# Rounding the turned short tile ahead of the exponentials, in a latent-attention kernel

### Which function is being tuned?

```python
q = (rms_norm(x @ wq_a.T) @ wq_b.T).reshape(b, s, 32, 192)     # 128 plain, 64 rotary
kv_c, k_pe = split(x @ wkv_a.T)                                 # 64 latent, 64 rotary
k_nope, v = split(rms_norm(kv_c) @ wkv_b.T)
scores = (q_nope . k_nope + rope(q_pe) . rope(k_pe)) * scale
probs = softmax(where(causal, scores, min))
x + (probs @ v) @ wo.T + (silu(x1) * x2) @ w3.T + b3
```

### Which lines change?

In each step ACT rounds the turned short tile of the step before first, ahead of both exponentials instead of behind them. And DVE forms the short rest ahead of the long rest instead of behind it. No instruction is added or removed, no buffer or semaphore changes, and the lists of PE, POOL and SP are the same.

```diff
@@ ScalarE, loop over s
                 w, u = s // WIN, s % WIN
+                if s >= 1:
+                    high_short(s - 1)
                 exp(s, LONG)
                 exp(s, SHORT)
-                if s >= 1:
-                    high_short(s - 1)
                 high_long(s)
@@ VectorE, loop over s
                 if 1 <= s <= STEPS:
+                    low_short(s - 1)
                     low_long(s - 1)
-                    low_short(s - 1)
```

### Where does the old version spend its time?

The page is one execution under the profiler, slowest core; times in us unless marked ns, Lnnn a source line. Parts: engine busy times, 40 slices in busy tenths (PEclk is TensorE's granted clock), DMA queues, the critical chain, the costliest instruction groups (busy, mean ns, idle before and its releaser), DMA issues. The chain is left out here.

```text
span 1475.1 us, 32508 instructions
## 1 busy us (share of the span) xinstructions
PE 1297.4 (88%) x12930; PEld 887.4 (60%) x12930; DVE 1066.0 (72%) x1648; ACT 939.9 (64%) x1658; POOL 777.7 (53%) x759
## 2 busy tenths in 40 slices
PE   3899995899999999999988999999999998479988
PEld 3787773566666666666656666666666666234433
DVE  3755553788888889888888888888888889522321
ACT  3644541777777787787876778787787787612110
POOL 0222020877777777777766777777777872000100
PEclk9999996999999999999999999999999999799999
DMA  4011104698989989798897989889788897899995
GB/s 162 30 57 37 50 8 143 117 169 143 169 161 168 161 149 173 142 169 173 154 158 132 165 145 180 166 148 170 142 156 154 162 166 144 192 188 239 245 219 122
DMA packets 566982, 218.48 MB, mean 148 GB/s; under 512 B 508720, under 2 KB 548272, under 8 KB 566192
## 3 DMA queue, kind: packets, MB, share of 16 engines
q1 hardware_dynamic: 556336, 191.75, 69.0%
q0 software_dynamic: 10496, 24.66, 7.2%
HBM read 48.57 MB, written 25.17 MB: 50 GB/s over the span
## 5 line engine op out<-in xcount | busy, mean ns | idle before, releaser
L739 ACT ACTIVATE prob_long_sb<-score_long,shift_sb 128x1024 f32<-128x1024 f32 (+3 forms) x256 | 244.9, 957 | 219.3 <-DVE shift_sb L854 219.1
L860 DVE TENSOR_TENSOR prob_hl_sb<-prob_long_sb,prob_hl_sb 128x1024 f16<-128x1024 f32 (+3 forms) x256 | 335.7, 1311 | 0.0
L854 DVE TENSOR_REDUCE shift_sb<-score_long 128x1 f32<-128x1024 f32 (+3 forms) x256 | 260.0, 1016 | 71.6 <-PE score_long L654 67.8
L829 POOL TENSOR_TENSOR ql_sb<-qf_sb,qh_sb 128x512 f16<-128x512 f32 x124 | 145.0, 1170 | 204.2 <-ACT qh_sb L759 204.1
L747 ACT ACTIVATE prob_hl_sb<-prob_long_sb 128x1024 f16<-128x1024 f32 (+3 forms) x256 | 233.0, 910 | 0.0
L846 POOL TENSOR_TENSOR qf_sb<-qf_sb,rot_sb 64x512 f32<-64x512 f32 x124 | 183.7, 1482 | 9.5
L651 PE MATMUL score_long<-key_hi,qh_sb 128*128 128x512 f16 (+3 forms) x512 | 175.9, 344 | 9.5 <-DVE ql_sb L914 8.6
L685 PE MATMUL acc<-ch,prob_t_sb 128*128 128x65 f16 x1664 | 178.0, 193 | 0.0
L683 PE MATMUL acc<-ch,prob_t_sb 128*128 128x65 f16 x1664 | 177.6, 194 | 0.3 <-DMA prob_t_sb<-prob_hl_sb 0.3
L684 PE MATMUL acc<-cl,prob_t_sb 128*128 128x64 f16 x1664 | 177.7, 191 | 0.0
L664 PE MATMUL flip<-ident_sb,prob_short_sb 128*128 128x128 f32 x640 | 117.0, 281 | 65.4 <-DVE ptl_short_sb L866 65.3
(11 more groups left out here) (180 smaller groups left out, 3315.3 us busy)
## 6 DMA issues: line engine op xcount, KB each, us to landing
o<-o_sb SPq DMA_DIRECT2D x32, 512.0 KB, 4.1
o_nat_sb<-o SPq DMA_DIRECT2D x32, 512.0 KB, 6.7
rot_sb<-qf_sb POOLq DMA_DIRECT2D x248, 64.0 KB, 2.8
wo_sb<-wo SPq DMA_DIRECT2D x16, 512.0 KB, 4.2
wqk_sb<-wqk SPq DMA_DIRECT2D x16, 320.0 KB, 4.5
x_sb<-x SPq DMA_DIRECT2D x4, 1024.0 KB, 4.7
y<-y_sb SPq DMA_DIRECT2D x16, 256.0 KB, 2.0
prob_t_sb<-prob_hl_sb SPq DMA_TRANSPOSE x256, 4.7
```

The source lines that it names most:

```text
L739: nc.scalar.activation(prob[kind][:, s % 2, 0:width(s, kind)], score_of(s, kind), ACT.Exp, bias=shift[:, s % (2 * WIN), kind:kind + 1], sc ...
L854: nc.vector.tensor_reduce(shift[:, s % (2 * WIN), kind:kind + 1], score_of(s, kind), AX.X, ALU.min).then_inc(shift_ready[kind], 1)
L860: nc.vector.tensor_tensor(prob_hl[:, s % NHL, n:2 * n], prob[LONG][:, s % 2, 0:n], prob_hl[:, s % NHL, 0:n], ALU.subtract).then_inc(lo_rea ...
```

### What were the times without the change?

| | us |
|---|---|
| median of 3 runs | 1473.96 (1468.43 to 1487.34) |
| the profiled execution's own time | 1476.83 |
| its span, first to last instruction | 1475.1 |
| of it before the first long minimum of attention | 257.4 |
| the 256 steps of attention, to the last long minimum | 997 |
| what follows | 220 |

### What was predicted before the run?

No engine is full; engines waiting around PE set the pace. Removing 80 us, less 15.9 x 2.2 or 3.4 of new waits, saves 45 or 26, taken as 37: 1440 profiled, 1437 median, range 1405 to 1468.

### What happened to the run time?

Faster: a run takes 3.9% less time than it did.

The changed kernel takes 1417.13 us (median of 3 runs, 1417.02 to 1420.72) against 1473.96: a ratio of 0.9605, 95% interval 0.9501 to 0.9709. The steps of attention, from the first long minimum to the last, fell from 996.9 us to 938.0. That is 58.9 of the 59.9 us by which the spans differ.

A forecast was written before the change was run, and what follows sets the result against it.

The forecast's parts named there:

- What the change removes: PE's delays before turning, for the short rest: 85 us by listed waits plus 0.16 each, of which 80 was taken.
- The rounding must come early too: On ACT: otherwise the short rest waits for the rounding; ACT stands idle 1.77 us until 908.85, PE has turned at 908.22.
- The rounding costs nothing at k0, but does at k2 and k3: On ACT: 0.60 us fits idle time at k0; 0.41 and 0.49 at k2 and k3 stand ahead of the short exponential.
- The new waits before the short scores: PE's added waits for the short exponential: 2.2 or 3.4 us a pair of windows, over 15.9 pairs.
- B: Second half window of a pair: 0.63 us turning delay lost, exponential waits 0.67 to 0.9-1.2, length 14.1 to 14.5.
- C: Third half window of a pair: 1.0 us of turning delays removed, exponential waits 0.2 before, 0.3 after.
- A: First half window of a pair: 0.9 us of turning delays removed, exponential waits 0.3 before, 1.0 after.
- D: Fourth half window of a pair: 2.5 us of turning delays removed, exponential waits 1.0 before, 1.85 or 3.1 after.
- Long rests miss POOL: On DVE: no long rest waits for a POOL operation; 65 us saved, 1409 us; chance 0.12.
- The exponentials give it all back: On ACT: no rounding fits idle time, costing 1.26 us a half window, 5.0 a pair; no change, 1474; chance 0.24.
- A long rest meets POOL at k1: On DVE: the 1024-wide rest waits 1.25 us in every half window; 43 us slower, 1517; chance 0.06.
- my sign of being wrong: PE's waits for the exponentials growing by as much as 65 us, or long rests of 2 us at k1.

The follow-up runs named there:

- the two copies: Changed kernel plus one further 512-column ACT copy in each half window, behind the rounding: at k0 1417.4 us, at k2 1444.86 us.
- POOL narrowed: POOL's five rotary operations work on 8 of 512 columns: changed kernel 1408.77 us, kernel before 1446.47 us.
- the first experiment: Against the kernel before, only DVE's short rest moved ahead of the long rest, ACT keeping the old order: 1579.77 us, ratio 1.0713.

### Why was the prediction right, and what it got too small?

I predicted 1437 us, 1405 to 1468, and faster with 0.56; it became 1417.1, faster. The mechanism was right. The gain was 57 us instead of 37, mostly because one term of the sum, the new waits, was put too large.

- **What the change removes.** Predicted: all turning delays, 85 us by the listed waits, of which I took 80. By the starts it was 84.0, and none is left. The 5 us I held back for the first windows were not needed.
- **The rounding must come early too.** Shown: the short rest without it is 7% slower.
- **The rounding costs nothing at k0, but does at k2 and k3.** Shown by the two copies for k0 and k2. For k3 it is not shown by a run of its own.
- **The new waits before the short scores: the mis-sized term.** Predicted 2.2 or 3.4 us a pair, 35 or 54 us, of which I meant to use the middle. (The middle of 45 and 26 us saved is 35.5, not 37: 1438 instead of 1437.) Measured 62.7 - 34.4 = 28.3 us. In the pair shown, B was as stepped through: 0.77 late at k2 (0.45 to 0.77 predicted), 0.43 at k3 (0.45), 14.42 us long (14.1 to 14.5). C was near its value too, 0.27 late for 0.3. The excess lies in A, 0.52 late instead of 1.0, and in D, 1.53 instead of 1.85 or 3.1. There the 640-wide rest slipped past POOL (0.90 and 0.82), which I had allowed for as the upper case of the sum only in part. The pair shown is at the low end in A. Without the first and the last pair and a longer window in the middle (31.67 us, and 34.78 before: not all windows repeat), the means are A 0.78, B 1.10, C 0.32 and D 1.50 (before: 0.33, 0.68, 0.18 and 0.95), so most of the excess lies in D. With 84 for 80 and 28 for 44, the sum comes to 56, against the 57 measured.
- **Long rests miss POOL** (0.12, 1409 us). True of the 640-wide rest in D, 0.82 or less in 15 of 16 places, and in A in 4 of 15 (up to 0.92). In B, where it had slipped past POOL in 14 of 16 places before, it did so in one. The time lies between this case and the forecast. The mean of the 640-wide rests fell from 1482 to 1331 ns over the whole. With POOL narrowed the changed kernel took 1408.8.
- **The exponentials give it all back** (0.24). Did not happen: 28 us came back, not 84.
- **A long rest meets POOL at k1** (0.06). The meeting happened in some places, and the loss that was to reach PE in full did so in few. In half window A of the pair shown the 1024-wide rest took 1.62 instead of 1.21, since it caught only the end of POOL's last operation. The long minimum behind it was done at 855.56 + 0.94 = 856.50. The long exponential started at 856.85, held by ACT's own rounding, so the 0.52 before the short scores at 858.29 is not due to the meeting. Four of the 64 rests took 2.0 to 2.1 us, my sign of being wrong, and behind two of them, in half windows B, the short scores of k3 were 0.95 late instead of 0.43. The mean of these rests rose from 1222 to 1304 ns.
- **What would show it.** The turning wait (under 15) is gone; the exponential wait (30 to 50) is 41.2; ACT's wait for the long minimum fell; the even window (near 29) is 14.44 + 14.42 = 28.86; the odd one (30 to 31.5) is 29.90, just below. The 640-wide rest's mean, expected near its old value, fell by a tenth.

The rows of the change's 1024-wide rest in half window A, and of ACT and PE behind it:

```profile
854.01 1.62 DVE L860 TENSOR_TENSOR prob_hl_sb<-prob_long_sb,prob_hl_sb 128x1024 f16<-128x1024 f32 x1
855.56 0.94 DVE L854 TENSOR_REDUCE shift_sb<-score_long 128x1 f32<-128x768 f32 x1
```

```profile
856.59 0.39 ACT L754 ACTIVATE pth_short_sb<-flip 128x256 f16<-128x256 f32 x1
856.85 0.92 ACT L739 ACTIVATE prob_long_sb<-score_long,shift_sb 128x768 f32<-128x768 f32 x1
```

```profile
857.71 0.22 PE L654 MATMUL score_long<-mask_b_sb,ident_b_sb 128*128 128x128 bf16 x1
858.29 0.39 PE L651 MATMUL score_short<-key_hi,qh_sb 128*128 128x512 f16 x1 [0.36 <-ACT prob_short_sb L739]
```

### What carries over to other kernels?

Where engines run lists in order and wait for one another, look for the operation that another engine wants soonest and see what stands ahead of it; then move every link of its chain, since one link alone may close a ring and lose far more than the change can gain. Count such a wait from start to start on the engine that sets the pace: that sum gave all times of the table but one within 4 us. A delay that comes from a shared resource is worth taking off the urgent chain, even where it can't be removed.

### What did the runs show that I had not expected?

- Moving one operation on one engine, with the same work, cost 106 us (the ring of the first experiment).
- Waiting of 69 us in DVE's long rests cost the changed kernel 8 to 11 us of time. The same kind of waiting, 62 us of it, cost the old order 28.
- POOL's operations on few columns are short, but one can still stand long for the port. With POOL narrowed in the changed kernel, L842 on 128 x 8 elements and L846 on 64 x 8 both took 0.20 us as a median, where in the changed kernel their fastest on 512 columns took 1.26. Yet L842's mean was 0.44, as 39 of its 124 took up to 0.96, each of them beside a long rest.
